# Suffix sums from added pairs of V tiles, small products at full array size, and one quarter of Wo loaded at another point

**Profile.** One profiled execution on the slowest core, in us unless ns is written; L12 is line 12 of the kernel. 1 busy time (PEld: TensorE's weight loads), 2 busy tenths in 40 slices (PEclk: granted clock), 3 DMA queues, 4 the chain that ended last, 5 costly groups with the idle time before them and its releaser, 6 DMA issues.

```text
span 2317.1 us, 39467 instructions; the slowest of 8 cores (2308.1 to 2317.1 us)
## 1 busy us (share of the span) xinstructions
PE 2217.4 (96%) x14744; PEld 1192.9 (51%) x14744; DVE 1042.4 (45%) x1501; ACT 1312.5 (57%) x1524; POOL 154.5 (7%) x296
## 2 busy tenths in 40 slices
PE   4899999999999989799999999999999999999996
PEld 3576667666776644444444444444444444444443
DVE  4545554554545435744444444544443222232335
ACT  3544443444444433576667766677766665666684
POOL 0000000000000000000000000000000000000020
PEclk9999999999999999999999999999999999999998
DMA  9779888878889683888888788787885454656587
GB/s 236 194 182 264 237 220 237 238 228 234 239 232 243 165 173 91 237 228 246 245 232 248 228 244 243 240 243 226 244 245 157 137 146 140 168 139 165 151 229 253
DMA packets 105147, 489.24 MB, mean 211 GB/s; under 512 B 11720, under 2 KB 11736, under 8 KB 79360
## 3 DMA queue, kind: packets, MB, share of 16 engines
q1 hardware_dynamic: 63360, 331.38, 49.1%
q0 software_dynamic: 41600, 155.34, 26.7%
HBM read 503.45 MB, written 16.78 MB: 225 GB/s over the span
## 4 chain that ended last, share of the span: by engine, by line
PE 88%; DVE 4%; DMA 3%; ACT 2%; issue 2%; DVEq 0%; ACTq 0%; SPq 0%; POOL 0%; POOLq 0%
PE R L1333 38%; PE R L1343 17%; PE R L1124 13%; PE R L1137 10%; PE R L1214 3%; PE R L1249 3%; PE R L1201 3%; DVE stats L572 1%; DMA fs<-DownR 1%; DMA wv<-WvR 1%; PE R L1149 1%; DVE bst L809 1%; DMA fs<-UpL 1%; PE R L1221 0%; DVE x L803 0%
## 5 line engine op out<-in xcount | busy, mean ns | idle before, releaser
L1333 PE MATMUL R<-h_T,tt 128*128 128x512 bf16 x4032 | 870.7, 379 | 1.4 <-DVE tt L765 1.4
L1333 PEld LDWEIGHTS R<-h_T,tt 128*128 128x128 bf16 x4032 | 394.3, 98 | 476.7 <-issue 1.6
L993 ACT ACTIVATE strip<-R 128x512 bf16<-128x512 f32 (+3 forms) x384 | 183.0, 489 | 390.6 <-DVE R L671 272.9
L1137 PE MATMUL R<-wv,arena_a 128*128 128x128 bf16 x4096 | 262.6, 222 | 29.6 <-ACT arena_a L939 14.4
L1137 PEld LDWEIGHTS R<-wv,arena_a 128*128 128x128 bf16 x4096 | 247.2, 100 | 42.6 <-issue 32.4
L1124 PE MATMUL R<-arena_a,wk 128*128 128x512 bf16 x1024 | 248.7, 381 | 3.8 <-DVE Kb L609 2.4
L1012 ACT ACTIVATE tt<-fs,s_up 128x1024 bf16<-128x1024 f32 x126 | 143.7, 1140 | 136.3 <-PE R L1333 136.3
L765 DVE TENSOR_TENSOR tt<-tt,G_b 128x1024 bf16<-128x1024 bf16 x126 | 87.2, 692 | 182.5 <-ACT G_b L1015 182.5
L1012 ACT ACTIVATE tt<-fs,s_gate 128x1024 bf16<-128x1024 f32 x126 | 142.8, 1133 | 15.2 <-DMA fs<-GateL 14.7
L1124 PEld LDWEIGHTS R<-arena_a,wk 128*128 128x128 bf16 x1024 | 97.8, 98 | 101.1 <-issue 7.9
L765 DVE TENSOR_TENSOR tt<-tt,strip 128x1024 bf16<-128x1024 bf16 x126 | 87.2, 692 | 138.9 <-ACT strip L1015 138.8
(11 more groups left out here) (205 smaller groups left out, 2489.5 us busy)
## 6 DMA issues: line engine op xcount, KB each, us to landing
arena_x<-DownR SPq DMA_DIRECT2D x64, 1024.0 KB, 9.9
fs<-UpL SPq DMA_DIRECT2D x126, 512.0 KB, 6.0
fs<-GateL POOLq DMA_DIRECT2D x126, 512.0 KB, 8.1
arena_x<-UpL SPq DMA_DIRECT2D x32, 1024.0 KB, 7.6
arena_x<-GateL SPq DMA_DIRECT2D x32, 1024.0 KB, 8.5
abx<-UpL SPq DMA_DIRECT2D x32, 1024.0 KB, 8.1
abx<-GateL SPq DMA_DIRECT2D x32, 1024.0 KB, 8.7
fs<-DownR SPq DMA_DIRECT2D x64, 512.0 KB, 5.1
```

The costliest lines, as they stand in the source:

```text
L993: s.activation(pst[e % 4][:, 0:nt * 128], bank[e % 3][:, 0:nt * 128], AF.Exp).then_inc(sx, 1)
L1137: ins = t.matmul(bank_of(n)[:, (c % 4) * 128:(c % 4 + 1) * 128], h_Tv[:, dc, c * 128:(c + 1) * 128], wv[h % 2][:, dc * 128:(dc + 1) * 128] ...
L1333: ins = t.matmul(reg[:, t0:t1], w_t[:, dc * 128:(dc + 1) * 128], h2_Tv[:, dc, t0:t1], start=(dc == 0 and t0 % 512 == 0), stop=(dc == DC - ...
```

**Old kernel.**

- median time: 2316.23 us
- span of the profiled execution (slowest of its cores): 2317.1 us
- cores: 2308.1 to 2317.1 us, granted clock 0.988 to 0.993
- TensorE matmul busy: 2217.4 us (96%)
- VectorE busy / ScalarE busy: 1042.4 us (45%) / 1312.5 us (57%)
- 165 to 780 us: TensorE, VectorE, ScalarE busy: 604.8, 315.6, 264.1 us of 615, clock 1.00
- the two loads of `wo1` behind the sums of absolute values, issued: 799.7 and 800.2 us
- first matmul of the output projection, one with `wo1`: 829.1 us
- VectorE add of 128x1024 bf16 (in the FFN stage): 692 ns
- VectorE reduction of 128x2048 f32 in the loop: 2275 ns

**Task.**

```python
x = x + _layernorm(_L0_attn_ref(_layernorm(x), Wq, Wk, Wv, Wo))
x = x + _layernorm(_L0_ffn_ref(_layernorm(x), W_up, W_gate, W_down))
# attention, 16 heads of 128, T = 2048:
scores = jnp.einsum('bthd,bshd->bhts', q, k)
scores = scores * jnp.tril(jnp.ones((T, T)))      # multiplied, not set to -inf
attn = jax.nn.softmax(scores / T ** 0.5, axis=-1)
out = jnp.einsum('bhts,bshd->bthd', attn, v).reshape(B, T, H * Dh) @ Wo
```

**Change tried.** V tiles c and c+8 are added on VectorE into `vpair`, eight pairs in one instruction; `suffix` sums the eight pairs. The stationary operand becomes a 128-column window of a matrix of 8 zero and 128 one columns, so that the result has 128 rows, of which rows 8 and up are multiplied by zero rows of `G_b`, now 128 rows high. `vpair` lies in the place of the second quarter of `wo1`, whose load moves behind the last suffix sum.

```diff
-    G = np.zeros((QT, TQ), np.float32)
+    G = np.zeros((128, TQ), np.float32)
...
-    U = np.zeros((128, QT, QT), np.float32)
-    for k in range(QT):
-        U[:, k, k + 1:] = 1.0
+    U = np.zeros((128, QT + 128), np.float32)
+    U[:, QT:] = 1.0
...
+    vpair = at(arena_bc_h, "vpair", (128, QT * vw), BF16, delta=half_b + 8 * D - 2 * QT * vw - 16)
...
             ld_wo(0, 0)
-            ld_wo(0, 1)
             for i in range(4):
                 g.wait_ge(ab_f[i], NAB // 4)
             ld_wo(0, 2)
             ld_wo(0, 3)
+            g.wait_ge(pj, unit["u", H - 1] + 1)
+            ld_wo(0, 1)
             g.wait_ge(pj, unit["k", H - 1, 3] + 1)
...
             def copy_u(h):
...
-                v.tensor_copy(vsufT[h % 3][:, :], bank_of(n)[0:QT, 0:vw]).then_inc(ev, 1)
+                v.tensor_copy(vsufT[h % 3][:, :], bank_of(n)[:, 0:vw]).then_inc(ev, 1)
+
+            def pair(h):
+                if h == 0:
+                    v.wait_ge(v1s, 3)
+                    v.wait_ge(l1_tr, 2 * TT)
+                else:
+                    v.wait_ge(pj, unit["u", h - 1] + 1)
+                v.wait_ge(*copied["v", h, 3])
+                v.tensor_add(vpair, Vb[h % 3][:, 0:QT * vw], Vb[h % 3][:, QT * vw:TT * vw]).then_inc(vp, 1)
...
             absum((0, 2))
+            pair(0)
             for h in (0, 1):
                 copy_k(h, 3)
             for h in (0, 1):
                 copy_u(h)
+                if h == 0:
+                    pair(1)
...
                         copy_v(h, b)
+                        if b == 3:
+                            pair(h)
...
-                t.wait_ge(*copied["v", h, 3])
-                for c in range(TT):
-                    ins = t.matmul(bank_of(n)[0:QT, 0:vw], U_b[:, (c % QT) * QT:(c % QT + 1) * QT],
-                                   Vb[h % 3][:, c * vw:(c + 1) * vw],
-                                   start=(c == 0), stop=(c == TT - 1), skip_group_check=True)
+                t.wait_ge(vp, h + 1)
+                for k in range(QT):
+                    ins = t.matmul(bank_of(n)[:, 0:vw], U_b[:, QT - 1 - k:QT - 1 - k + 128],
+                                   vpair[:, k * vw:(k + 1) * vw],
+                                   start=(k == 0), stop=(k == QT - 1), skip_group_check=True)
...
-                        ins = t.matmul(ps_pv(k), G_b[0:QT, k * 128:(k + 1) * 128],
-                                       vsufT[h % 3][0:QT, :],
+                        ins = t.matmul(ps_pv(k), G_b[:, k * 128:(k + 1) * 128],
+                                       vsufT[h % 3][:, :],
                                        start=False, stop=True, skip_group_check=True)
```

More of the change, by code:

```diff
@@ L55, in core_consts @@
     masks[1] = float(par.owned[1 - parity][0] < par.owned[parity][0])
-    G = np.zeros((QT, TQ), np.float32)
+    G = np.zeros((128, TQ), np.float32)
     for k in range(QT):
         G[k, k * 128:(k + 1) * 128] = 1.0
-    U = np.zeros((128, QT, QT), np.float32)
-    for k in range(QT):
-        U[:, k, k + 1:] = 1.0
+    U = np.zeros((128, QT + 128), np.float32)
+    U[:, QT:] = 1.0
     return dict(masks=np.ascontiguousarray(masks.transpose(1, 0, 2)).reshape(128, 256).astype(BF),
-                Gmat=G.astype(BF), Umat=U.reshape(128, QT * QT).astype(BF),
+                Gmat=G.astype(BF), Umat=U.astype(BF),
                 identb=np.eye(128, dtype=np.float32).astype(BF))
@@ L112, in build_program @@
     masks_in = nc.dram_tensor("masks", [128, 256], BF16, kind="ExternalInput").ap()
-    G_in = nc.dram_tensor("Gmat", [QT, TQ], BF16, kind="ExternalInput").ap()
-    U_in = nc.dram_tensor("Umat", [128, QT * QT], BF16, kind="ExternalInput").ap()
+    G_in = nc.dram_tensor("Gmat", [128, TQ], BF16, kind="ExternalInput").ap()
+    U_in = nc.dram_tensor("Umat", [128, QT + 128], BF16, kind="ExternalInput").ap()
     identb_in = nc.dram_tensor("identb", [128, 128], BF16, kind="ExternalInput").ap()
@@ L183, in build_program @@
     scr = at(tdn1_h, "scr", (128, 2 * EC), F32)
-    vsufT = [at(tdn1_h, f"vsufT{i}", (QT, vw), BF16, delta=288 * i) for i in range(3)]
+    vsufT = [at(tdn1_h, f"vsufT{i}", (128, vw), BF16, delta=288 * i) for i in range(3)]
     masks_b = at(tdn1_h, "masks_b", (128, 256), BF16, delta=1088)
-    U_b = at(tdn1_h, "U_b", (128, QT * QT), BF16, delta=1600)
+    U_b = at(tdn1_h, "U_b", (128, QT + 128), BF16, delta=1600)
     tdn2 = sb("tdn2", (128, TQ), BF16)
+    vpair = at(arena_bc_h, "vpair", (128, QT * vw), BF16, delta=half_b + 8 * D - 2 * QT * vw - 16)
     aob = [silu_t, tdn2]
     G_b_h = nc.alloc_sbuf_tensor("G_b", [128, TQ], BF16)
-    G_b = G_b_h.ap()[0:QT, :]
+    G_b = G_b_h.ap()
     qm_sign = [strip0_h.ap(), G_b_h.ap()]
@@ L266, in build_program @@
     pb, rc, oc = S("pb"), S("rc"), S("oc")
+    vp = S("vp")
     sv, sp = S("sv"), S("sp")
```

**Effect.** The kernel needs nearly the same time, 0.38% less.

The changed kernel takes 2308.74 us (median of 6 runs) against 2316.31 us. The ratio is 0.9962 (95% interval 0.9949 to 0.9976), so the change is 5.6 to 11.8 us faster.

The account below looks back on a forecast made before the run. TensorE, about 98% busy in the attention stage, was taken to set the pace. Gains of about 8, up to 9 and about 1 us, less 1 to 2 and 0.4, were summed to about 17 us: 2299 us, range 2294 to 2308.

Parts of the forecast that it names:

- Each change of array size costs 0.1 us of TensorE, about 10 us in all: Small products in values step and suffix sum entry: 0.1 us lost per size change, up to 9 us plus about 1.
- Eight matmuls less save 0.6 us a head, 8 us in the loop: Suffix sum: eight matmuls take 0.45 us where next work started after 1.04; about 8 us for 14 heads in the loop.
- The adds on VectorE cost 1 to 2 us: Attention loop: 16 adds of about 0.7 us; one behind a copy and a reduction can delay a mask, 1 to 2 us.
- The prologue loses 0.4 us: Prologue, before the attention loop: suffix(1) now waits for an add, about 0.4 us.
- The late quarter of Wo loses nothing: Load issued at 800 us lands near 823, before the output projection starts at 829; nothing counted for it.

**Why the prediction was right in direction and too large in size.**

The forecast was 2299 us, 17 us less than before, with a range of 2294 to 2308. The median measured is 2308.74 us, 0.7 us above that range; by the ratio to the kernel before the gain is 9 us (2307.5 us), just inside it. So the direction was right and about half of the gain was missing. The terms of the forecast's sum also give 16 us and not 17 (10 and 8 less 1 to 2 and 0.4), which is small beside that.

The main cause of the gain is that the small products no longer change the used size of TensorE's array: with that alone, 16 matmuls a suffix sum and no adds, the kernel takes 2306.7 us, ratio 0.9958, against 0.9962 for the whole change.

- *Each change of array size costs 0.1 us of TensorE, about 10 us in all.* Right. The groups before and after the small products and at the entry of the suffix sums became 10.6 us shorter, 0.10 us each, and as much so with full size alone. In the kernel before, the weights of the last suffix sum also began to load only when its first matmul started (both at 792.91 us), while full-size ones began 0.05 us ahead (782.85 and 782.90 us). The Trainium skill (TensorEngine Tiling (Array Packing), Tiling Modes, Key Properties) says that changing the tiling mode drains TensorE. If an operand of 8 rows or 8 columns counts as another mode, the steps are that drain, and the trace agrees, with 0.10 us for one change; it does not tell the drain from the weights that load late.
- *Eight matmuls less save 0.6 us a head, 8 us in the loop.* This is the step that failed. The times from a suffix sum to the next work became 2.2 us shorter in sum over the loop's 14 heads, and 0.6 us of these came with full size alone. It priced the matmuls and did not ask what the work behind them waits for. A suffix sum stands between two projection blocks (512 columns of a head's K each). Blocks take two PSUM banks in turn, and each piece of work that needs a bank counts, the suffix sum too. So the K block behind it uses the bank of the K block ahead of it, and must wait until VectorE has copied that one out. On core 6 the next block starts 0.94 us after the end of the last matmul of the block ahead in 10 of the 14 heads, whatever stands between: 0.11 us until the copy starts, 0.69 us of copy, 0.15 us to the matmul. In the kernel before, the 16 matmuls took 1.04 us and hid this wait; eight are about 0.45 us of work, and what is left of the 0.94 us is wait. TensorE's waits for K copies in the loop rose from 3.0 to 5.7 us (6.3 on two cores).
- Three runs bear that out. With the added pairs and 8 matmuls but the old small size, the ratio is 0.9987 and the loop 3.3 us shorter, where the removed matmuls had taken some 0.5 us in each of 14 heads. With the suffix sum moved into the middle of a block and its bank kept out of the order, it costs 0.47 us in each head, 6.6 in place of 13.0 us for the 14; the ratio is 0.9944 and the loop 3.3 us shorter than with the whole change, as other waits grew. With the adds cut to 16 columns, which leaves the sums out from the third head on, the waits for K copies fall by only 0.3 us.
- *The adds on VectorE cost 1 to 2 us.* In the loop that is about right by the waits and too much by the time: cut to 16 columns, the adds give back 1.3 us of waits (0.3 of them for K copies) but 0.5 us of the loop. One wait shows how: an add of 0.70 us between a V copy and a head's normalization left TensorE waiting 1.46 us for the result, 1.03 us with the short add and about 0.5 us in the kernel before. With full size alone, which has no adds, it is 0.65 us, so part of that wait is not the add but TensorE that now comes earlier.
- *The prologue loses 0.4 us.* About right on most cores: TensorE waited 1.3 us for the second add, and from the first suffix matmul to the first score it took 3.2 us in place of 2.7. But behind this wait the granted clock of cores 2 and 4 was 0.76 and 0.70 from 145 to 150 us, where it was 1.00 on the six others, and these two cores reached the loop's first suffix sum 1.7 us later; core 4 is the slowest core of the profiled execution. The same loss of 1.7 us is on one core in each of the three other kernels with the adds, 5 cores of 32 in all, and on none of 16 in the two kernels without them. That the wait for the add brings it on is likely by this, and was not tried alone.
- *The late quarter of Wo loses nothing.* It landed in time for the output projection. But from the last matmul with Wo's first half to the second weight block of the FFN all four kernels with the late load take 0.7 us more (median of the cores 93.9 us or a little above, against 93.2 us in the kernel before and about that with full size alone). Half of it lies in the projection's second half (61.95 against 61.6 us), half in the first FFN block (19.45 against 19.1). Whether the later transfers do this was not tried alone.

The sum as measured: 10.6 and 2.2 us gained, some 2 us of new waits given back in the loop, 0.5 in the prologue, 0.7 between the halves of Wo and the FFN, which makes 9.6 us, against 8.8 us by the ratio; the 1.7 us of lower clock on some cores are not in this sum. Size and halving had nearly the same weight in the forecast, 10 and 8 us; the first gave almost five times as much as the second.

**What to carry to other kernels.**

Before pricing a group of matmuls that is to be shortened, look one group further: which buffer does the next one write, and when does its last reader let go? An extra unit in a rotation of two banks puts its two neighbours on one bank, and then the group between them can only be shortened down to the length of the copy. A few small products with 8 rows or columns among full-size ones can be worth more as zero-padded full ones than as fewer ones.

**What was not expected of the hardware.**

A matmul of 129 columns with a stationary operand of 128 x 8 was not cheaper than one with 128 x 128: 16 took 1.04 us to the next start, the change back to full size among it, against 0.95 us, and within a suffix sum one followed the other after 59 ns at either size. The cost of a change of size was very even: in the mean 96 ns going in and 101 ns coming out of the small products of the values step, over 95 places.
